# Value products of a head pair split over two slots, with statistics and routing steps spread over more slots, in an eight-core layer kernel

### What is the reference?

```python
x = x + attn(layernorm(x))      # x: [4, 4096, 2048] f32
x = x + ffn(layernorm(x))       # 8 experts of width 1024, best 2 of each token, and 1 shared expert

def attn(x):                    # 16 heads of 128
    q = silu(x @ Wq.T); f = sigmoid(x @ Wk.T); v = x @ Wv.T
    log_f = log_sigmoid(f)      # decay per channel; k = 1 - exp(log_f)
    # S_t = diag(f_t) S_{t-1} + outer(k_t, v_t);  o_t = q_t @ S_t, in chunks
    return rmsnorm(o) @ Wo.T
```

### Which lines change?

In passes 2 to 4 (slots 31 and up) each value product is made in two halves of two token tiles each: half 0 at the end of the even slot as before, half 1 in the odd slot behind it, between the output of the head before and the transposes. ACT's order changes with it: gates come ahead of the output copy in the odd slots that hold a half, and the transposed keys and gates come ahead of the output copy in the others. The next load of value weights is issued after half 1. Layer-norm statistics, their ACT step and the transposes stand in three successive slots, and pass 1 has its own spacing. The leftover routing is cut into one step for each of slots 1, 2, 3, 4 and 6. In the last slot the early partial sums of the output product cover heads 0 to 13 in place of 0 to 14, the first of them ahead of the last head's `pe_o`, and the third is cut in two around the last `pe_o`.

```diff
-    def pe_v(self, t, q, j):
+    def pe_v(self, t, q, j, a):        # one half a; the calls that want both loop over a
...
-        if step == 1:
             self.pe_gate(t, n0 + 2, take)
+        elif step == 2:
             self.pe_x2(t, n0 + 3, take)
-        elif step == 2:
+        elif step == 3:
             self.pe_rank(t, n0 + 2, take)
             self.pe_gate(t, n0 + 3, take)
-        else:
+        elif step == 6:
             self.pe_rank(t, n0 + 3, take)
...
         for g in range(31, NG):                     # pe_program
             q, h = QH[g]
             if g + 1 < NG:
                 self.pe_k(t, g + 1)
+            else:
+                self.pe_wo(t, 4, 0, 0, 0, 14)
             if g > 31:
                 self.pe_o(t, g - 1)
-            if g == NG - 1:
-                self.pe_wo(t, 4, 0, 0, 0, 15)
+            if g - 1 in VAT and g > 32:
+                self.pe_v(t, VAT[g - 1][0], VAT[g - 1][1], 1)
             self.pe_kt(t, g)
...
-            if q >= 2 and 1 <= h <= 3:
+            if q >= 2 and h in LEFT:                # LEFT = (1, 2, 3, 4, 6)
                 self.pe_left(t, q - 1, h, self.take)
-            if h in (2, 5, 8, 11) and q < 4:
-                self.pe_ln(t, q + 1, h // 3, self.xb)
+            if h in (4, 7, 10, 13) and 1 < q < 4:
+                self.pe_ln(t, q + 1, (h - 4) // 3, self.xb)
...
             if g in VAT:
-                self.pe_v(t, VAT[g][0], VAT[g][1])
+                self.pe_v(t, VAT[g][0], VAT[g][1], 0)
...
-        self.pe_wo(t, 4, 0, 2, 0, 15)
+        self.pe_wo(t, 4, 0, 2, 0, 7)
         self.pe_o(t, NG - 1)
+        self.pe_wo(t, 4, 0, 2, 7, 14)
...
-            if g > 31:                              # act_program
-                self.act_ob(a, g - 1)
-            self.act_kt(a, g)
-            if g + 1 < NG:
-                self.act_gates(a, g + 1)
+            if g - 1 in VAT and g > 32:
+                self.act_gates(a, g + 1)
+                self.act_ob(a, g - 1)
+                self.act_v(a, VAT[g - 1][0], VAT[g - 1][1], 1)
+                self.act_kt(a, g)
+            else:
+                self.act_kt(a, g)
+                if g + 1 < NG:
+                    self.act_gates(a, g + 1)
+                if g > 31:
+                    self.act_ob(a, g - 1)
...
-            if h in (1, 4, 7, 10) and 1 < q < 4:    # dve_program: before the slot's gates
-                self.dve_stats1(v, ln_index(q + 1, h // 3))
+            if h in (4, 7, 10, 13) and 1 < q < 4:
+                self.dve_norm(v, ln_index(q + 1, (h - 4) // 3), self.xb)
...
-            if h in (1, 4, 7, 10) and 1 < q < 4:    # dve_program: behind the slot's chain
-                self.dve_norm(v, ln_index(q + 1, h // 3), self.xb)
+            if h in (2, 5, 8, 11) and 1 < q < 4:
+                self.dve_stats1(v, ln_index(q + 1, h // 3))
...
         for g, (q, h) in enumerate(QH):             # pool_program
+            if g > 32 and g - 1 in VAT:
+                self.pool_wv_next(p, VAT[g - 1])    # waits for half 1
             if g + 1 < NG and QH[g + 1][0] and w_index(g + 1) + 2 < 64:
                 self.pool_wk(p, w_index(g + 1) + 2)
                 self.pool_wq(p, w_index(g + 1) + 2)
```

More of the change, by code:

```diff
@@ L90 @@
 VN = {u: i for i, u in enumerate(VU)}
+LEFT = (1, 2, 3, 4, 6)
+LATE = ((1, 2), (3, 4), (6,))
 def t_count(g, n):
@@ L438, in pe_v @@
         t.wait_ge(self.a_ln, 2 * (ln_index(q, nt - 1) + 1))
[L439 to L448, removed]
+        b = self.take(t, ("v", n, a), (self.a_v, 2 * n + a + 1))
+        for i in range(2 * a, min(2 * a + 2, nt)):
+            for k in range(16):
+                if a == 0 and i == 0 and k % 8 == 0:
+                    t.wait_ge(self.d_wv[k // 8], 16 * (v_index(q, j) + 1))
+                ins = t.matmul(self.ps[:, b, (i % 2) * 256:(i % 2 + 1) * 256],
+                               self.x_of(q)[:, k, i * 128:(i + 1) * 128],
+                               self.wv[:, k * 256:(k + 1) * 256], start=(k == 0), stop=(k == 15))
+        ins.then_inc(self.t_v, 1)
     def pe_wo(self, t, q, tt, dg, f0=0, f1=16):
@@ L493, in pe_wo_block @@
             for dg in range(4):
-                self.pe_wo(t, q, tt, dg, 15 if (q, tt) == (4, 0) and dg < 3 else 0)
+                self.pe_wo(t, q, tt, dg, 14 if (q, tt) == (4, 0) and dg < 3 else 0)
                 if dg == 0 and tt >= 2:
@@ L580, in pe_program @@
             self.pe_ln(t, 0, i, self.xp[i])
-        self.pe_v(t, 0, 0)
+        for a in range(2):
+            self.pe_v(t, 0, 0, a)
         for i in range(4):
@@ L584, in pe_program @@
         self.pe_k(t, 0)
-        self.pe_v(t, 1, 0)
+        for a in range(2):
+            self.pe_v(t, 1, 0, a)
         for g in range(31):
@@ L594, in pe_program @@
                 self.pe_sc(t, g)
-                if h in (2, 5, 8, 11):
-                    self.pe_ln(t, 2, h // 3, self.xb)
+                if h in (2, 6, 10, 14):
+                    self.pe_ln(t, 2, h // 4, self.xb)
             else:
@@ L606, in pe_program @@
             if g in VAT:
-                self.pe_v(t, VAT[g][0], VAT[g][1])
+                for a in range(2):
+                    self.pe_v(t, VAT[g][0], VAT[g][1], a)
         for g in range(31, NG):
@@ L627, in pe_program @@
             if g == NG - 1:
-                self.pe_wo(t, 4, 0, 1, 0, 15)
+                self.pe_wo(t, 4, 0, 1, 0, 14)
             self.pe_u(t, g)
@@ L725, in pe_hidden @@
             if b == 0 and ic < 3:
-                self.pe_left(t, 4, ic + 1, self.take8)
+                for step in LATE[ic]:
+                    self.pe_left(t, 4, step, self.take8)
     def pe_tail(self, t, b, c, wh, bk, w):
@@ L831, in act_ln, with act_v @@
                    self.pbf(b).rearrange("p (k t) -> p k t", t=128)).then_inc(self.a_ln, 1)
-    def act_v(self, a, q, j):
+    def act_v(self, a, q, j, p):
         n = VN[q, j]
         nt = 4 if q else 3
-        if q == 0 and j >= 2:
+        if p == 0 and q == 0 and j >= 2:
             a.wait_ge(self.t_u, 2 * (2 * j - 3) + 1)
-        elif q and v_index(q, j) >= 2:
+        elif p == 0 and q and v_index(q, j) >= 2:
             a.wait_ge(self.t_o, 2 * v_index(q, j) - 2)
[L841 to L846, removed]
+        a.wait_ge(self.t_v, 2 * n + p + 1)
+        m = min(2, nt - 2 * p)
+        a.copy(self.v_of(q, j)[:, 2 * p:2 * p + m, :],
+               self.ps[:, self.bank["v", n, p], 0:256 * m].rearrange("p (i e) -> p i e", e=256)
+               ).then_inc(self.a_v, 1)
     def act_gates(self, a, g):
@@ L940, in act_thq @@
                      scale=0.5).then_inc(self.a_thq, 1)
[L942 to L945, removed]
     def act_wo_block(self, a, q):
@@ L969, in act_program @@
         self.act_rs0(a, 4)
-        self.act_v(a, 0, 0)
+        for p in range(2):
+            self.act_v(a, 0, 0, p)
         self.act_rs0(a, 5)
@@ L978, in act_program @@
         self.act_gates(a, 0)
-        self.act_v(a, 1, 0)
+        for p in range(2):
+            self.act_v(a, 1, 0, p)
         a.wait_ge(self.d_cst, 32)
@@ L986, in act_program @@
                 self.act_kt(a, g)
-                if h in (2, 5, 8, 11):
-                    self.act_ln(a, 2, h // 3)
+                if h in (2, 6, 10, 14):
+                    self.act_ln(a, 2, h // 4)
             else:
@@ L996, in act_program @@
             if g in VAT:
-                self.act_v(a, VAT[g][0], VAT[g][1])
-            if not q and h in (2, 5, 8, 11):
-                self.act_rs1(a, ln_index(2, h // 3))
+                for p in range(2):
+                    self.act_v(a, VAT[g][0], VAT[g][1], p)
+            if not q and h in (1, 5, 9, 13):
+                self.act_rs1(a, ln_index(2, h // 4))
         for g in range(31, NG):
@@ L1003, in act_program @@
                 self.act_th1(a, g + 1)
-            if g > 31:
+            if g - 1 in VAT and g > 32:
+                self.act_gates(a, g + 1)
                 self.act_ob(a, g - 1)
-            self.act_kt(a, g)
-            if g + 1 < NG:
-                self.act_gates(a, g + 1)
-            if q >= 2 and h == 1:
+                self.act_v(a, VAT[g - 1][0], VAT[g - 1][1], 1)
[6 more added lines that the diff above has]
+                    self.act_ob(a, g - 1)
+            if q >= 2 and h == 2:
                 self.act_x2(a, 4 * (q - 2) + 3)
-            if h in (2, 5, 8, 11) and q < 4:
-                self.act_ln(a, q + 1, h // 3)
+            if h in (4, 7, 10, 13) and 1 < q < 4:
+                self.act_ln(a, q + 1, (h - 4) // 3)
             self.act_sp(a, g)
@@ L1016, in act_program @@
             if g in VAT:
-                self.act_v(a, VAT[g][0], VAT[g][1])
-            if h in (1, 4, 7, 10) and 1 < q < 4:
-                self.act_rs1(a, ln_index(q + 1, h // 3))
-            if q >= 2 and 1 <= h <= 3:
-                self.act_left(a, q - 1, h)
+                self.act_v(a, VAT[g][0], VAT[g][1], 0)
+            if h in (3, 6, 9, 12) and 1 < q < 4:
+                self.act_rs1(a, ln_index(q + 1, h // 3 - 1))
```

(50 more changed lines are left out.)

### Where does the old version spend its time?

One profiled execution on the slowest core, in us unless ns is written; L12 is line 12 of the kernel. 1 busy time (PEld: TensorE's weight loads), 2 busy tenths in 40 slices (PEclk: granted clock), 3 DMA queues, 4 the chain that ended last, 5 costly groups with the idle time before them and its releaser, 6 DMA issues.

```text
span 2442.7 us, 44283 instructions; the slowest of 8 cores (2412.6 to 2442.7 us)
## 1 busy us (share of the span) xinstructions
PE 2247.3 (92%) x15680; PEld 1403.8 (57%) x15680; DVE 1062.7 (44%) x2174; ACT 696.5 (29%) x1346; POOL 331.4 (14%) x539
## 2 busy tenths in 40 slices
PE   5898999888998899989889999999989999999977
PEld 4565664455554565455544448668567686675433
DVE  5675765665556665555543131121111211111366
ACT  3454542455415544244412101121211211111000
POOL 1110110121101111021111001102111111011240
PEclk9999999999999999999999999999999999999989
DMA  7999997697747877498679779799999998999998
GB/s 113 197 183 213 184 164 173 175 167 128 130 147 158 162 122 121 166 197 147 112 188 234 175 234 177 164 185 201 217 202 195 182 202 174 180 208 181 232 297 308
DMA packets 110735, 445.55 MB, mean 182 GB/s; under 512 B 12416, under 2 KB 12432, under 8 KB 100368
## 3 DMA queue, kind: packets, MB, share of 16 engines
q0 software_dynamic: 76640, 278.47, 66.7%
q1 hardware_dynamic: 33840, 163.59, 19.3%
HBM read 577.84 MB, written 109.05 MB: 281 GB/s over the span
## 4 chain that ended last, share of the span: by engine, by line
PE 65%; DMA 13%; DVE 10%; issue 7%; ACT 4%; DVEq 1%; ACTq 0%; POOL 0%; SPq 0%; POOLq 0%
PE ps L762 13%; PE ps L722 13%; PE ps L445 10%; PE ps L731 9%; PE ps L458 8%; PE ps L419 5%; DVE FW L1105 4%; PE ps L430 3%; DMA out<-acc 2%; DMA wr<-w_t 2%; DMA eo<-eos 1%; DMA x2d<-x2T 1%; DMA out<-y 1%; DVE Tt L1158 1%; PE ps L656 1%
## 5 line engine op out<-in xcount | busy, mean ns | idle before, releaser
L731 PE MATMUL ps<-xg,wr 128*128 128x304 bf16 (+1 forms) x2048 | 268.1, 284 | 6.0 <-issue 5.9
L762 PE MATMUL ps<-wr,gb 128*128 128x512 bf16 x1152 | 251.7, 381 | 8.5 <-DMA wr<-w_t 6.2
L722 PE MATMUL ps<-xg,wr 128*128 128x256 bf16 x2048 | 247.4, 274 | 8.8 <-ACT eos L1065 5.8
L430 PE MATMUL ps<-xT,wq 128*128 128x512 bf16 x1024 | 248.1, 386 | 5.9 <-DMA wq<-wq_t 3.3
L419 PE MATMUL ps<-xT,wk 128*128 128x512 bf16 x1024 | 235.6, 384 | 14.4 <-ACT x2T L905 7.9
L1045 ACT ACTIVATE sil<-ps 128x256 bf16<-128x256 f32 (+2 forms) x160 | 74.7, 469 | 609.8 <-PE ps L722 453.8
L1583 POOL DMA_DIRECT2D wr<-w_t x240 | 128.3, 548 | 879.9 <-PE ps L731 390.9
L458 PE MATMUL ps<-wo,ob 128*128 128x512 bf16 x1024 | 230.9, 384 | 9.8 <-DVE y L1283 6.0
L1432 DVE TENSOR_TENSOR gb<-sil,ps 128x256 bf16<-128x256 bf16 (+1 forms) x128 | 62.4, 488 | 407.8 <-PE ps L722 311.9
L445 PE MATMUL ps<-wv,xT 128*128 128x256 bf16 x2048 | 233.8, 276 | 0.1
L731 PEld LDWEIGHTS ps<-xg,wr 128*128 128x128 bf16 x2048 | 200.9, 98 | 50.1 <-issue 7.8
(11 more groups left out here) (159 smaller groups left out, 2638.7 us busy)
## 6 DMA issues: line engine op xcount, KB each, us to landing
wr<-w_t POOLq DMA_DIRECT2D x240, 512.0 KB, 30.1
wv<-wv_t POOLq DMA_DIRECT2D x64, 512.0 KB, 8.5
wk<-wk_t POOLq DMA_DIRECT2D x64, 512.0 KB, 10.8
wq<-wq_t POOLq DMA_DIRECT2D x64, 512.0 KB, 8.5
xs<-x2T SPq DMA_DIRECT2D x40, 512.0 KB, 19.5
y1d<-y SPq DMA_DIRECT2D x20, 1024.0 KB, 7.0
xst<-xs SPq DMA_DIRECT2D x40, 512.0 KB, 20.3
eo<-eos SPq DMA_DIRECT2D x40, 512.0 KB, 9.0
```

Of the source, the lines that this page charges most:

```text
L430: ins = t.matmul(self.ps[:, b, :], self.wq[i % 2][:, k * 128:(k + 1) * 128], self.xT[q % 2][:, k, :], start=(k == 0), stop=(k == 15))
L722: ins = t.matmul(self.ps[:, bk, 0:w], self.wr[c % NRING][:, k * 128:(k + 1) * 128], rhs, start=(k == 0), stop=(k == 15))
L731: ins = t.matmul(self.ps[:, bk, 0:w], self.wr[c % NRING][:, k * 128:(k + 1) * 128], self.xg[(b - 1) % 2][:, k, 256:256 + w], start=(k == 0 ...
L762: ins = t.matmul(self.ps[:, bk, :], lhs, self.wr[c % NRING][:, dg * 512:(dg + 1) * 512], start=(ic == 0), stop=(ic == 7))
```

### How fast was the old version?

| what | before |
|---|---|
| median of 3 runs | 2450.09 us (2442.45 to 2479.93) |
| the profiled execution | 2444.39 us, its span 2442.7 us |
| PE busy | 2247.3 us (92% of the span) |
| DVE busy | 1062.7 us (44%) |
| ACT busy | 696.5 us (29%) |
| key product, L419 | 235.6 us in 1024 matmuls |
| query product, L430 | 248.1 us in 1024 matmuls |
| value product, L445 | 233.8 us in 2048 matmuls |
| from issue to landing: wv / wk / wq loads | 8.5 / 10.8 / 8.5 us |
| PE busy, stretch 740 to 880 us (slots of one pass) | 119.82 us of 140, granted clock 0.95, DMA share 0.83 |
| PE busy, stretch 1060 to 1240 us (slots of the next) | 161.43 us of 180, granted clock 0.98, DMA share 0.74 |

### Faster or slower?

The kernel now needs 2.4% less time.

The changed kernel is faster: its time stands to that of before as 0.9759, with a 95% interval of 0.9718 to 0.98. On 2445 us that is 59 us less (49 to 69 us). The ratio is taken from undisturbed executions on both sides (2381.81, 2384.9 and 2388.56 us of the changed kernel); the plain median of all its runs, 2539.26 us, holds two executions in which four cores had a granted clock of 0.81 to 0.83.

A forecast was written before the change was run, and what follows sets the result against it. The prediction took PE to set the pace in passes 2 to 4, idling at fixed waits. Its terms, 20 + 8 + 6 + 2 - 3 = 33 us, brought 2450 to 2417 us, range 2396 to 2441 us.

The forecast's parts named there:

- The chain behind the odd slot: Odd slots: mask to kd takes DVE 5.5 us against PE's about 7 us; earlier gates bring kd in time.
- the sum for split and order: Passes 2 to 4 save 20 us of kd waits, 8 of kT waits, 2 in the last slot, less 3.
- New waits: Allowance of 3 us set against the gains, for new waits and a slightly lower granted clock.
- Two terms put at nothing: Passes 0 and 1, given no term, and the expert part, called untouched: no gain counted in either.
- The routing term: Passes 2 to 4: one routing step per slot saves about 6 of 11.7 us that ranks wait for sel.
- The way to the other side: Value weights load some 4 us later, key weights behind; 2 us waits in 24 head pairs lose 48 us: 2465 us.

### Why was the prediction right in kind and wrong in size?

The prediction was 2417 us, 33 us less; measured are 59 us less. By the ratio that is some 2386 us, below the range of 2396 to 2441 us; to "faster by over 2%" it had given a chance of 0.14. Its direction held, its size did not.

**The main cause.** Before, ACT handled in each slot the finished output (two instructions, some 1.2 us) ahead of the transposed keys kT and the gates for the next head. Whatever PE and DVE needed next stood behind work that nobody was waiting for. In odd slots DVE's mask, which stands behind its two gate steps, came late, and with it kd, and PE's transposes in the even slot behind waited for kd (1.16 us); in the same even slot PE then waited for kT (0.65 to 0.75 us). The split works on the other side: half a value product, 3.66 us of PE work, now stands ahead of the odd slot's scores, so ACT and DVE have that much longer for the gates. A pair of slots without other work took 25.6 us. With the value product split, ACT's order changed and the last slot's partial sums that this order needs, it took 23.5 us, and the kernel was 46 us faster (ratio 0.981). These edits are the main cause of the measured 59 us. PE has hardly any idle time left in such a pair (core 4, before and then after: stretch, length, busy time of PE first, granted clock and DMA share):

```profile
645.00:670.60 25.60, 23.61 (x178) 14.90 (x176) 14.50 (x31) 11.49 (x24) 3.17 (x6) 1.00 0.76 129
```

```profile
631.00:654.50 23.50, 23.47 (x178) 14.95 (x176) 14.58 (x31) 11.69 (x25) 3.17 (x6) 1.00 0.89 158
```

In such a pair the order is the larger part: with the value products whole it brought the pair to 23.9 us, the split with the old order to 24.9 us. By the whole kernel the two are not told apart (32 us, interval 26 to 38 us, with the last slot's partial sums; 25 us, interval 21 to 30 us). They overlap, 57 us by their sum and 46 us together. The wait for kd explains little of that: it lost 13.4 us by the order, 11.1 us by the split and 21.6 us by both. Most of the overlap, 8.6 us, lies in the eleven longer pairs; which wait makes it is not shown. The Trainium skill, page PSUM — Partial Sum Buffer, section Engine vs sequencer instructions, says that the queues of ScalarE, VectorE and GpSimdE are strict first-in first-out; the trace of before agrees: the transposes that feed kT's copy ended at 877.12 us, and the copy began at 878.77 us, behind both instructions of the output copy. From the timeline of before:

```profile
877.73 0.68 ACT L877 ACTIVATE ob<-ps,nw 128x512 bf16<-128x512 f32 x1
...
878.30 0.60 ACT L878 ACTIVATE sq<-ps 128x512 bf16<-128x512 f32 x1
...
878.77 0.60 ACT L921 COPY kT<-ps 128x512 bf16<-128x512 bf16 x1
...
879.73 0.38 PE L556 MATMUL ps<-v,kT 128*128 128x128 bf16 x4 [0.65 <-ACT kT L921]
```

**The chain behind the odd slot: right, with less room than was said.** The prediction said that the scores end before the gates are there, that DVE needs 5.5 us from the mask to kd against 7 us of PE work, and that earlier gates bring kd in time. After, the gates were ready over 3 us before the scores ended, DVE took 5.55 us from mask to kd, and the transposes waited for nothing. But PE's work there was 6.2 us and not 7 (from 869.39 to 876.74 us, less the wait of 1.16 us), and after the change kd ended only 0.25 us ahead of the transposes.

**The step that failed: the sum for split and order.** The prediction took discounts on two lines of the list of waits, 20 of the 24.6 us for kd and 8 of the 12.1 us for kT, added 2 us for the last slot and set 3 us against it: 27 us for edits that measured 46 us when they were run without the others. The discounts were too large: on core 4, 33.4 us of these waits went (kd 25.0 to 3.4 us, kT 12.2 to 0.4 us), not 28. And it put at nothing what the same edits do to other lines. The key product's wait for x2T, 7.6 us, went; waits for th fell by 5.5 us; those at the end of pass 4 (for Sp and sq) fell by 4.3 us, where 2 us were set; and the PE time booked as busy fell by 5.6 us. New waits came to 17 us in place of 3 us, but 6.8 us of them stand at the value halves in place of 5.0 us of the key product's waits for qt. In all, the stretch of passes 2 to 4 became 45 us shorter on this core, 38.6 us of it waits.

A better sum was at hand in the trace of before: the length of a regular pair less its PE work, 25.6 less 23.6, 2.0 us in each of 24 pairs, 48 us. Its nearness to the measured 46 us is in part luck. Only nine pairs were regular, and these gave 2.1 us each; the eleven longer pairs inside the passes gave 1.4 us each, and 12.8 us came at the heads of passes 3 and 4 and at the end of pass 4.

**Two terms put at nothing.** The prediction counted nothing for passes 0 and 1, which took 8.1 us less (6.0 us with the new spacing of pass 1 alone); in the slot behind them 4.7 us were lost again. It called the expert part untouched; 7.4 us of the difference lie there (below).

**The routing term: right only in company.** The prediction gave 6 of 11.7 us to one routing step per slot. With that alone the kernel took the same time (1.0009): the waits for sel and x2T went, 18.7 us, and 11.3 us of waits of the xb transposes behind them and smaller ones came. With split and order in place, the spread of statistics and routing took about 5 us more off the time up to the expert part, which the intervals of the whole runs do not tell from nothing.

**New waits: 3 us were allowed, more came.** In the changed kernel the transposes of xb waited 9.1 us more, since normalization and transposes now stand in the same slot: 4.5 and 4.6 us in slot 4 of passes 2 and 3, where DVE's routing stands just ahead of them, and 2.5 us in slot 10 of each. From the timeline of after, slot 4 of pass 2:

```profile
492.52 0.81 DVE L1101 TENSOR_SCALAR xb<-xb,mv 128x2048 bf16<-128x2048 bf16 x1
...
493.58 1.86 PE L405 MATMUL ps<-iden,xb 128*128 128x128 bf16 x16 [4.53 <-DVE xb L1101]
```

**The way to the other side: seen, but small.** The prediction feared 2 us of waits for weights in each of 24 pairs. Key weights did land later (13.0 us from issue, 10.8 before), and value weights are asked for half a slot later. PE waited 10.1 us for both in passes 2 to 4, in three places of core 4; 48 us were feared. The largest, 6.7 us, is in the first slot of pass 2 and comes with another edit. With pass 1 spaced as before and all else changed, no core waited more than 1.3 us there for key weights; with the new spacing of pass 1 alone, four cores waited 6.2 to 7.7 us. This spacing moves the load of an input tile (xb) to 348.52 us, just ahead of the key weights at 350.94 us. That the one delays the other is likely, but not shown.

**What the expert part gave.** 7.4 us of the difference lie behind the first expert matmul, where the change leaves the instructions and their order as they were. Kernels with other parts of the change differ there from before by -8.5 to +1.1 us (with the spacing of pass 1 alone -6.4 us, though this kernel as a whole was no faster), and the cores of one execution by more: 1126.5 to 1160.9 us before. It is not shown that the change caused it; it stays open.

### What carries over to other kernels?

In a chain of engines with in-order queues, give each engine's work in the order in which others wait for it, and put results that are needed a slot later (here an output copy) last; that order, with the partial sums it needs, was worth 32 us of 2445. Estimate such a change from the length of a period against the work of its bottleneck engine rather than from single lines of a list of waits, and do it for each kind of period: the regular ones gave 2.1 us here and the others 1.4 us. A move that removes a wait ahead of another late input only renames the wait: the next group's own inputs must be in time too, and that can be tested by making the move alone.

### What did the runs show of the hardware?

One wait for weights cost more than its length. In the first slot of pass 2 the changed kernel's key product waited 6.67 us for a load, and its 16 matmuls then took 5.55 us in place of 3.61 us. Timeline of after, and the granted clock (third from the end) of the wait and of the matmuls behind it:

```profile
354.72 3.61 PE L422 MATMUL ps<-xT,wk 128*128 128x512 bf16 x16
...
369.63 5.55 PE L422 MATMUL ps<-xT,wk 128*128 128x512 bf16 x16 [6.67 <-DMA wk<-wk_t]
```

```profile
366.00:369.70 3.70, 0.07 (x1) 0.10 (x2) 2.40 (x8) 0.00 (x0) 0.00 (x0) 0.60 1.04 242
369.70:376.00 6.30, 6.30 (x30) 2.81 (x31) 0.00 (x0) 0.60 (x1) 0.27 (x1) 0.69 1.04 213
```

The clock was 0.60 over the end of the wait and 0.69 over the 6.3 us behind it. In finer steps it was 1.00 up to 366 us, 0.50 from 368 to 373 us, 0.71 in the next and 1.00 from 374 us on, so about two thirds of the time of the 16 matmuls ran at the lower level of 1.2 GHz, for 1.9 us more. The Trainium skill, page TensorE: Matmul & The Clock Gate, section HAM oscillation — how this bites in real kernels, tells of waits for DMA after which matmuls start at the lower clock; the trace agrees with it here. The load landed 18.5 us after its issue (the median of all loads of key weights is 13.0 us). The DMA share stood at 1.04 in both rows, with the weights of the output product and y among the traffic; but it stood as high at the same place of the kernel before (1.04 from 372 to 374 us), where this core waited for no weights. A full DMA alone does not explain the late load.
